# Four graph layers on one core: diagonals first, a running copy, final blocks beside the joining stage, one centring product

## The diff under test

- In the edge stages ScalarE writes the diagonal of group j + 2 ahead of the tail of group j, and VectorE writes Wd of group j + 2 right behind the scan of group j.
- The attention stage multiplies the reciprocal deviation by isrep, so that rows of edges that are no representative become zero. The node stage then walks its groups backwards and scans instead of copying, which spreads the representative's row over its run (the running copy). The message stage loads these rows, transposed already, where it gathered and transposed them.
- The final turns and the source stage scale relu rows by a column and add x2 on VectorE, and have one product by the centring matrix where they had two. The joining stage does the same with two additions and one product instead of three.
- The source stage goes ahead of the joining stage; two final turns stand beside each turn of the joining stage (14), 28 beside the first hop as before, and 8 behind it.

```diff
@@ -411,6 +412,9 @@
             dve.wait_ge(S("sq"), at(p, "sq", g + 1))
             dve.reciprocal(sdv[:, b], sdv[:, b]).then_inc(S("rc"), 1)
             dve.wait_ge(S("rc"), at(p, "rc", g + 1))
+            if p["tail"] == "tanh":
+                dve.tensor_tensor(sdv[:, b], sdv[:, b], isrep[:, ds(g * TG, TG)], ALU.mult).then_inc(S("u"), 1)
+                dve.wait_ge(S("u"), at(p, "u", g + 1))
             dve.wait_ge(S(f"o{j}"), at(p, f"o{j}", i * 16))
             for t in range(TG):
                 ins = dve.tensor_scalar(ringO[:, j, t], yb[:, b, t], mv[:, b, t, 0:1], sdv[:, b, t:t + 1],
...
+                    if j + 2 < NJ:
+                        build_W(p, i, j + 2, p["w"])
                     if p.get("gather") and j == HALF:
                         stage_after(p, i, 0)
                     if ln and j:
                         ln_sum(p, i, j - 1)
                     if ln and j > 1:
                         ln_scale(p, i, j - 2)
-                    if j + 2 < NJ:
-                        build_W(p, i, j + 2, p["w"])
                 build_W(p, i, 0, p["w"])
                 build_W(p, i, 1, p["w"])
...
+                    if p["own"] and j + 2 < NJ:
+                        diag(i, j + 2)
                     tail(i, j)
                     if ln and j:
                         root(i, j - 1)
-                    if p["own"] and j + 2 < NJ:
-                        diag(i, j + 2)
                 if p["own"]:
                     diag(i, 0)
...
@@ -941,7 +952,11 @@
                     else:
                         k = j + NB if j + NB < NJ else j
                         dve.wait_ge(S(f"o{k}"), at(p, f"o{k}", i * 16))
-                    dve.tensor_copy(ndt(j % NB)[:, 0], ps[0:D, DB + j % 2, 0:GW]).then_inc(S("y"), 1)
+                    dve.wait_ge(S("y"), at(p, "y", g))
+                    after = ndt((j - 1) % NB if j else (NJ - 1) % NB)[:, 0, 0:1]
+                    dve.tensor_tensor_scan(ndt(j % NB)[:, 0, ::-1], keepT[0:D, ds(down(i, j) * GW + 1, GW)][:, ::-1],
+                                           ps[0:D, DB + j % 2, 0:GW][:, ::-1], after,
+                                           ALU.mult, ALU.add).then_inc(S("y"), 1)
         def mlp_act(p):
...
+        def down(i, j):
+
+            return (NI - 1 - i) * NJ + NJ - 1 - j
+
         def mlp_sp(p):
...
+
+            def load_ends(i, j):
+                sp.dma_start(xdT_of(j), NDT[i * NJ + j][:, 0]).then_inc(S(f"s{j}"), 16)
             for j in range(NJ):
                 load(0, j)
+                if j < 3:
+                    load_ends(0, j)
             def turn(i, last):
...
+                    sp.wait_ge(S("cv"), at(p, "cv", g + 1))
+                    sp.nop(nofuse=True)
+                    if j + 3 < NJ:
+                        load_ends(i, j + 3)
+                    elif not last:
+                        load_ends(i + 1, j + 3 - NJ)
             with sp.Fori(0, NI - 1) as i:
                 turn(i, False)
...
@@ -1031,14 +1061,12 @@
             def turned(i, j):
                 g = i * NJ + j
-                pe.wait_ge(S(f"g{j}"), at(p, f"g{j}", (i + 1) * (16 * TG * 2)))
+                pe.wait_ge(S(f"g{j}"), at(p, f"g{j}", (i + 1) * (16 * TG)))
                 pe.wait_ge(S(f"m{j}"), at(p, f"m{j}", (i + 1) * 16))
                 pe.wait_ge(S("y"), at(p, "y", g))
                 pe.wait_ge(S("th"), at(p, "th", g))
                 for t in range(TG):
                     pe.transpose(ps[0:D, DB, t * P:(t + 1) * P], ringG[:, j, t], ident[:])
-                for t in range(TG):
-                    pe.transpose(ps[0:D, DB + 1, t * P:(t + 1) * P], ringS[:, j, t], ident[:])
                 pe.matmul(ps[0:D + 2, DB + 2, 0:GW], WE[:], aux[:, j], start=True, stop=True).then_inc(S("D"), 1)
             def message(i, j):
@@ -1046,11 +1074,12 @@
                 pe.wait_ge(S("y"), at(p, "y", g + 1))
                 pe.wait_ge(S("th"), at(p, "th", g + 1))
                 pe.wait_ge(S("u"), at(p, "u", before(i, j)))
+                pe.wait_ge(S(f"s{j}"), at(p, f"s{j}", (i + 1) * 16))
                 for t in range(TG):
                     o = ps[:, OB + j % 2, t * P:(t + 1) * P]
                     e = slice(t * P, (t + 1) * P)
                     pe.matmul(o, xsT_of(j)[:, e], WM[:, 0], start=True, stop=False)
-                    pe.matmul(o, xdT[:, e], WM[:, 1], start=False, stop=False)
+                    pe.matmul(o, xdT_of(j)[:, e], WM[:, 1], start=False, stop=False)
                     ins = pe.matmul(o, heT[:, e], WM3[:], start=False, stop=True)
                 ins.then_inc(S("cv"), 1)
@@ -1077,7 +1106,6 @@
                 g = i * NJ + j
                 act.wait_ge(S("D"), at(p, "D", g + 1))
                 act.wait_ge(S("cv"), at(p, "cv", g))
-                act.activation(xdT, ps[0:D, DB + 1, 0:GW], ACT.Copy)
                 act.activation(heT, ps[0:D + 2, DB + 2, 0:GW], ACT.Relu).then_inc(S("th"), 1)
...
                     if j + 1 < NJ:
                         load(i, j + 1)
                     if j:
                         store(i, j - 1)
+                load(i, 0)
+                spread(p["beside"], i, p["dense_sp"], group)
                 store(i, NJ - 1)
             for j in range(NJ):
                 sp.wait_ge(S(f"o{j}"), at(p, f"o{j}", 16 * NI))
...
         def join_pe(p):
             pe = nc.tensor
             with pe.Fori(0, NI) as i:
-                for j in range(NJ):
+                def group(j):
                     g = i * NJ + j
-                    for r in "mrs":
-                        pe.wait_ge(S(f"{r}{j}"), at(p, f"{r}{j}", (i + 1) * 16))
+                    pe.wait_ge(S(f"s{j}"), at(p, f"s{j}", (i + 1) * 16))
+                    pe.wait_ge(S("u"), at(p, "u", g + 1))
                     pe.wait_ge(S("y"), at(p, "y", before(i, j)))
                     for t in range(TG):
                         o = ps[:, OB + j % 2, t * P:(t + 1) * P]
                         e = slice(t * P, (t + 1) * P)
-                        pe.matmul(o, join_buf(j % 2)[:, 0, e], cent[:], start=True, stop=False)
-                        pe.matmul(o, join_buf(j % 2)[:, 1, e], AN[0:D], start=False, stop=False)
-                        ins = pe.matmul(o, (wc, wq)[j % 2][0:D + 2, 2 * GW + t * P:2 * GW + (t + 1) * P], AM[:],
-                                        start=False, stop=True)
+                        ins = pe.matmul(o, (wx, w1)[j % 2][0:D + 2, 2 * GW + t * P:2 * GW + (t + 1) * P], CM[:],
+                                        start=True, stop=True)
                     ins.then_inc(S("cv"), 1)
+                spread(p["beside"], i, p["dense_pe"], group)
+
+        def joined(p, i, j):
+
+            dve = nc.vector
+            g = i * NJ + j
+            x = join_buf(j % 2)
+            dve.wait_ge(S(f"m{j}"), at(p, f"m{j}", (i + 1) * 16))
+            dve.scalar_tensor_tensor(out=x[:, 0], in0=x[:, 1], scalar=col[:, A_N:A_N + 1], in1=x[:, 0],
+                                     op0=ALU.mult, op1=ALU.add).then_inc(S("th"), 1)
+            dve.wait_ge(S("th"), at(p, "th", g + 1))
+            dve.wait_ge(S(f"r{j}"), at(p, f"r{j}", (i + 1) * 16))
+            dve.scalar_tensor_tensor(out=x[:, 2], in0=x[:, 2], scalar=col[:, A_M:A_M + 1], in1=x[:, 0],
+                                     op0=ALU.mult, op1=ALU.add).then_inc(S("u"), 1)
         def join_dve(p):
             with nc.vector.Fori(0, NI) as i:
-                for j in range(NJ):
+                def group(j):
+                    if j + 1 < NJ:
+                        joined(p, i, j + 1)
                     ln_sum(p, i, j)
                     if j:
                         ln_scale(p, i, j - 1)
+                joined(p, i, 0)
+                spread(p["beside"], i, p["dense_dve"], group)
                 ln_scale(p, i, NJ - 1)
...
@@ -1619,7 +1664,7 @@
             sp = nc.sync
             between(0)
             for c in range(CH):
-                sp.wait_ge(R("p3"), dat(p, "p3", i * CH + c + 1))
+                sp.wait_ge(R("un"), dat(p, "un", i * CH + c + 1))
                 sp.nop(nofuse=True)
                 if not is_last(p, i):
                     load_end(p, i + 1, c)
@@ -1651,11 +1696,10 @@
                 pe.matmul(bank(p, c), WN[0:D], cols(w2, p, c), start=True, stop=True).then_inc(R("pn"), 1)
             between(0)
             for c in range(CH):
-                pe.wait_ge(R("rn"), dat(p, "rn", i * CH + c + 1))
+                pe.wait_ge(R("un"), dat(p, "un", i * CH + c + 1))
                 for q in range(CR):
                     o = ps[0:p["sub"], DB + c, q * P:(q + 1) * P]
-                    pe.matmul(o, part(w2, p, c, q), cent[:], start=True, stop=False)
-                    ins = pe.matmul(o, part(wh, p, c, q, D + 1), AN[:], start=False, stop=True)
+                    ins = pe.matmul(o, part(wh, p, c, q, D + 1), CN[:], start=True, stop=True)
                 ins.then_inc(R("p3"), 1)
             between(1)
@@ -1688,6 +1732,10 @@
         def end_dve_turn(p, i, between):
```

(90 more changed lines are left out.)

3 lines of the change are left out of this document (removed).

## What the kernel has to compute

```python
x = _layernorm(x + gcn3(x))                 # three graph convolutions
x = _layernorm(x + attention(x))            # segment softmax, tanh
x = _layernorm(x + message_layer(x))
x = _layernorm(x + mean_agg_two_hops(x))
...
def _mlp(h, W, b, gamma, beta):             # statistics over all rows
    h = jax.nn.relu(h @ W + b)
    mu = jnp.mean(h, axis=0)
    var = jnp.mean(jnp.square(h - mu), axis=0)
    return gamma * (h - mu) * jax.lax.rsqrt(var + EPS) + beta
node_feat = _mlp(x, W_node, ...)
edge_feat = _mlp(edge_attr, W_edge, ...)
message = jnp.concatenate([x[row], x[col], edge_feat], axis=1)
message = _mlp(message, W_msg, ...)
agg = jax.ops.segment_sum(message, col, num_segments=N)
return agg + node_feat
...
neigh1 = mean_agg(h); neigh2 = mean_agg(neigh1)
return 0.5 * neigh1 + 0.5 * neigh2
```

## The kernel as it stood

| what | value |
|---|---|
| median of three runs | 6,216.61 us (6,210.91 to 6,233.72) |
| the profiled execution | 6,220.6 us, span 6,218.8 us |
| TensorE (PE) busy | 4,080.5 us, 66% |
| VectorE (DVE) busy | 2,954.3 us, 48% |
| ScalarE (ACT) busy | 2,219.7 us, 36% |
| GpSimd (POOL) busy | 2,267.7 us, 36% |
| granted TensorE clock, mean | 0.81 |
| one VectorE copy of 96x512 out of PSUM, message stage | 0.69 us |
| moved from and to memory | 102 GB/s over the span |

### Profiler output for the unedited kernel

One profiled execution on the slowest core, in us unless ns is written; L12 is line 12 of the kernel. 1 busy time (PEld: TensorE's weight loads), 2 busy tenths in 40 slices (PEclk: granted clock), 3 DMA queues, 4 the chain that ended last, 5 costly groups with the idle time before them and its releaser, 6 DMA issues. The chain is left out here.

```text
span 6218.8 us, 90693 instructions
## 1 busy us (share of the span) xinstructions
PE 4080.5 (66%) x22724; PEld 3107.2 (50%) x22724; DVE 2954.3 (48%) x9962; ACT 2219.7 (36%) x4947; POOL 2267.7 (36%) x2356
## 2 busy tenths in 40 slices
PE   4158778788777777786015555878568888896332
PEld 1035455566666555554015542656556666675332
DVE  1035555554555676765555542322343444445554
ACT  3135565543455555554004443222002333342000
POOL 3757677200443322301730001777000333202777
PEclk9999899999899888898556666676667888897555
DMA  1023566554444444433422235222344433345442
GB/s 43 2 68 90 138 164 166 150 134 122 110 119 106 118 121 113 122 88 94 114 68 62 67 85 145 78 80 77 101 116 118 123 114 113 109 140 115 69 72 55
DMA packets 1007874, 635.89 MB, mean 102 GB/s; under 512 B 861796, under 2 KB 947091, under 8 KB 1007625
## 3 DMA queue, kind: packets, MB, share of 16 engines
q1 hardware_dynamic: 932488, 539.64, 31.6%
q0 software_dynamic: 75264, 95.01, 7.5%
HBM read 315.91 MB, written 320.33 MB: 102 GB/s over the span
## 5 line engine op out<-in xcount | busy, mean ns | idle before, releaser
L330 POOL DMA_INDIRECT ringG<-T,stg x980 | 944.4, 964 | 3046.4 <-DVE stg L339 2753.0
L466 PE MATMUL ps<-Wd,ringG 128*96 128x128 f32 x1960 | 438.1, 343 | 688.8 <-issue 248.6
L466 PEld LDWEIGHTS ps<-Wd,ringG 128*96 128x96 f32 x1960 | 337.8, 213 | 757.9 <-issue 748.7
L369 DVE TENSOR_TENSOR_SCAN zT<-keepT,zT,ps 96x512 f32<-96x512 f32 x343 | 436.1, 1271 | 432.2 <-PE ps L466 216.1
L515 ACT ACTIVATE sdv<-mv,epsc 128x4 f32<-128x4 f32 x196 | 58.3, 297 | 939.3 <-DVE mv L405 938.6
L1658 PE MATMUL ps<-AN,wh 97*125 97x128 f32 (+1 forms) x2016 | 386.1, 272 | 0.0
L1657 PE MATMUL ps<-cent,w 96*125 96x128 f32 (+1 forms) x2016 | 386.0, 272 | 0.0
L1695 DVE TENSOR_REDUCE dss<-wq 125x4 f32<-125x384 f32 (+1 forms) x252 | 139.3, 553 | 517.1 <-ACT wq L1678 517.1
L1436 PE MATMUL ps<-cent,wx 96*125 96x128 f32 x1600 | 338.7, 295 | 37.7 <-DVE wh L1506 37.1
L1515 DVE TENSOR_TENSOR wq<-wq,wc 125x384 f32<-125x384 f32 x200 | 104.0, 557 | 487.2 <-ACT wq L1481 486.8
L1201 POOL DMA_INDIRECT ringG<-TN,stg x196 | 191.5, 977 | 387.8 <-DVE stg L339 311.7
(11 more groups left out here) (347 smaller groups left out, 10035.4 us busy)
## 6 DMA issues: line engine op xcount, KB each, us to landing
ringS<-T SPq DMA_DIRECT2D x294, 192.0 KB
T<-ringO SPq DMA_DIRECT2D x245, 192.0 KB, 2.2
wx<-in_xT SPq DMA_DIRECT2D x200, 187.5 KB, 5.5
T<-wc SPq DMA_DIRECT2D x200, 187.5 KB
T<-wq SPq DMA_DIRECT2D x200, 187.5 KB
X2T<-w SPq DMA_DIRECT2D x200, 187.5 KB
w<-X2T SPq DMA_DIRECT2D x200, 187.5 KB, 2.4
out_x<-wc SPq DMA_DIRECT2D x200, 187.5 KB
```

Source lines behind the costliest of these rows:

```text
L330: pool.indirect_dma_start(ring[:, j, t, :], None, table, bass.IndirectOffsetOnAxis(ap=stg[:, k, TG * j + t:TG * j + t + 1], axis=0)).then_ ...
L369: dve.tensor_tensor_scan(zT[0:D, b], keepT[0:D, ds(g * GW, GW)], ps[0:D, ZB + b], last, ALU.mult, ALU.add).then_inc(S("z"), 1)
L466: ins = pe.matmul(o, ringG[:, j, t], Wd[:, b, t], start=True, stop=not p["own"])
```

## On the chip

New time over old: 0.942, so faster.

The changed kernel takes 5,862.2 us (median; 5,858.5 to 5,868.4) against 6,220.9 us before (medians of four runs each, taken together). The ratio is 0.942, 95% interval 0.940 to 0.944: 359 us less. The profiled execution spans 5,860.0 us at a mean granted clock of 0.81, as before.

The account below looks back on a forecast made before the run. No single engine was taken to bound the kernel, each stage having its own limit; savings of 110 + 30 + 5 + 60 - 5 + 149, about 350 us, were kept as 330, giving 5,885 us, range 5,770 to 6,030.

Parts of the forecast that it names:

- Attention stage: Attention stage: diagonals first cut its loop; VectorE and TensorE at clock 0.65 set 7.2 us a group, 110 us less.
- Message stage: Message stage: TensorE works 408 of 521 us at 0.68; dropping 4 transposes and one eviction a group saves 60 us.
- Joining stage: Joining stage, 338 us with VectorE at 137 us: takes in fourteen final turns and grows by 85 us.
- One centring product: Final turns and source stage: the dropped product is 88 of 160 us, much overlapped; VectorE becomes the limit near 8.7 us.
- The source stage: Source stage: its 13 turns save 30 us.
- The first hop: First hop, 554 us: saves 30 us, since its scans now queue behind the additions.
- Last final turns: End of the first hop: eight turns remain, 70 us instead of 244, with VectorE the limit near 8.7 us a turn.
- Place of the final turns: Fourteen final turns move beside the joining stage, which grows by 85 us; eight remain at the end.
- The rest: Convolutions with dense turns beside them 30 us less, last hop 5 us less, node stage about 5 us more.
- The way to a slower kernel: Final turns: clock falls to 0.5, turns pass 13 us, joining stage doubles, about 6,280 us; chance of slower 0.04.

## Looking back

### Why the prediction came out right in its sum

The forecast was 5,885 us, the kernel took 5,862 us. The sum is right to 23 us; several of its terms are not, and their errors cancel.

The main cause of the shorter time is two waits that went. First, ScalarE wrote the diagonals of group j + 2 only behind the tanh and the root of the group before; TensorE waited for them. With that one order put back alone, the kernel took 6,048.8 us, 187 us more, and the attention stage 433 us instead of 289. Second, the message stage gathered two sets of rows, four gathers of each to a group, and GpSimd needs 1.25 us for each gather. With a second, unread gather put back alone, the kernel took 6,016.4 us, 154 us more, and the stage 505 us, as before the change.

- **Attention stage, forecast 110 us, measured 160 us.** The mechanism was right: the loop through product, tanh, root, diagonal and segment product opened, and the wait for diagonals fell from 147 to 17 us. The size was off: the forecast took 7.2 us a group with TensorE at a clock of 0.65. With the wait gone the clock was 0.77, TensorE's busy time fell from 237 to 173 us for the same 1,176 instructions, and a group took 5.9 us. VectorE, at 239 of 289 us, is now the busiest engine. The table loads of ScalarE, nearly two a group, are still there. The Trainium skill, page "ScalarE: Activation LUTs", section "What ACT_TABLE_LOAD costs", gives about 1,283 ns for one, and the traces of the kernel before and of the changed one show 1,283 ns.
- **Message stage, forecast 60 us, measured 151 us.** This step failed. The forecast took TensorE as the limit, from 408 busy us of 521 at a clock of 0.68, and counted transposes and an eviction; the gather that the change drops was put at nothing. The limit was GpSimd: eight gathers of 1.25 us make 10.0 of the 10.3 us of a group. TensorE's busy share was no sign of a limit at that low clock: with the second gather back, it was busy 422 us at 0.59 for the 1,666 instructions that took 312 us at 0.79 without it. How far the stage would fall without the gather but with the transposes is open.
- **Joining stage, forecast to grow by 85 us, grew by 186 us.** This step failed as well. The forecast counted work and left out the order of it. The change put VectorE's addition for the next group, which waits for a load, ahead of the scaling of the last one, and the next load stands behind that group's store: a closed loop, 8.9 us a group where no final turn lies between. With the additions moved behind the scaling and nothing else changed, the stage fell from 524 to 454 us and the kernel to 5,781.9 us. Even without dense turns beside it the stage took 405 us, against 338 us before; how much of these 67 us is the order and how much the two additions themselves (1.5 us of VectorE a group) was not separated.
- **One centring product.** The source stage was forecast 30 us shorter and is 36 us shorter. Putting two products back in the source stage and in all final turns cost 35 us in all, so nearly the whole gain is the source stage's. The first hop was forecast 30 us shorter and is 5 us shorter: with two products it took 540 us against 546 us, so no gain from the products saved there shows beside VectorE's additions.
- **Last final turns, forecast 174 us less, measured 156 us.** This step failed too. The forecast took 8.7 us a turn, with VectorE as the new limit. With the final turns taken away from the joining stage, so that 22 run alone at the end, a turn took 233 / 22 = 10.6 us, where a source turn took 116 / 13 = 8.9 us. VectorE was busy only 7.6 us of the 10.6 (its addition took 0.73 us, estimated at 0.65). In 200 us of that trace TensorE waits ten times for loads, up to 3.5 us each and 34 us in all, and the clock is 0.87 instead of 0.94. That the loads make the difference is likely, not shown.
- **Place of the final turns.** Taking the 14 turns away from the joining stage cost 22 us, so the place is a small gain. By the forecast's own numbers it was worth 14 x 8.7 less 85, about 37 us.
- **The rest** was small, as forecast: the convolutions 28 us shorter for 30 forecast, the node stage 2 us shorter for 5 us longer, the second hop 1 us longer for 5 us shorter.

Together the attention and message stages gave 311 us where 170 had been forecast, and the four stages from the source stage to the last turns gave 11 us where 149 had been forecast. The sum came out right by luck: two misses of about 140 us had opposite signs. By these differences (an estimate) the kernel would have taken about 6,003 us with only the joining stage and its neighbours missed, and about 5,724 us with only the first two.

The way to a slower kernel, the clock falling to 0.5 in the final turns, did not come: it was 0.87 in the last turns. The joining stage, which it saw doubling, did grow by 55% (338 to 524 us), but in waits for loads. The clock did fall to 0.50, the lower of its two levels (1.2 GHz) throughout, in the joining stage when that ran alone, but there TensorE had 101 us of work in 405 us, and VectorE waited only 0.2 us for it.

The four parts put back one at a time (late diagonals, second gather, two products, no turns beside the joining stage) add up to 397 us (187 + 154 + 35 + 22), more than the 359 us of the whole. The difference, 38 us, has the sign of the joining stage's additions, with which the stage alone took 67 us more than before. With late diagonals the convolutions also ended 19 us later than in the kernel before, which makes that part larger than what the change gave. The additions were not taken out by themselves, so what makes up these 38 us is argued, not shown.

### What to carry to other kernels

Before a busy engine is taken for the limit of a stage, divide the stage by its groups and compare with every engine's instructions times their spacing, GpSimd's gathers included, and look at the granted clock: in the message stage here TensorE was busy 422 of 505 us at 0.59 while GpSimd set the pace. In an engine's program, try work that feeds another engine ahead of work that waits (it gave 187 us for ScalarE's diagonals; the same move for VectorE's Wd, with the diagonals late, took 16 us from the attention stage and left the convolutions 19 us longer), and put an instruction that waits for a load behind the work whose store the next load is queued after. When several parts change at once, price the order of waits and not only the work: here the order of VectorE's additions, with all the work kept, was worth 80 us.

### What the runs showed of the hardware

Back-to-back indirect gathers on GpSimd mostly start 1.25 us apart, 0.94 us busy and 0.30 us between, for 128 rows of 384 bytes, in the kernel before, in the changed one and with the second gather put back; 392 of them fix a stage at 505 us. With more waits in the stage TensorE's granted clock was lower, and the busy time of the same 1,666 instructions was 422 us (0.59) instead of 312 us (0.79).

The first load of a group in the joining stage (384 KB) took 3.6 us with no transfers of a final turn issued just ahead of it, and 8.2 us behind four loads and four stores of one. In the chain of waits of the changed kernel (start, length, what):

```profile
4319.41 3.58 DMA wx<-NDT
...
4332.30 0.26 SPq L1677
4332.87 1.45 SPq L1677
4334.64 8.17 DMA w<-NDT
```

SPq L1677 issues the stores of a final turn; the load issued right behind them took more than twice as long, and VectorE's next addition started only when it had landed, at 4,342.84 us.
